# Sixteen transposes of a feed-forward tile placed one by one between 16-bit products

### What does this kernel compute?

```python
# x: (32, 64, 512), 2048 tokens; W_gate, W_up: (1792, 512) fp16; W_down: (512, 1792) fp16
x = layernorm(x + attention(x))
out = cross_attention(x, ctx)             # its output is divided by its norm below
x = layernorm(x + out / norm * g * sqrt(64))
gate = x @ W_gate.T
up   = x @ W_up.T
h = silu(gate) * up
x = layernorm(x + h @ W_down.T)
```

### Which lines change?

The four transposes that spread the norms of half a tile no longer follow the 16 gate and up products of a chunk as a burst. One stands after each of four products inside the up half of chunks 2 and 4 (before: after chunks 1 and 3). The eight transposes of x stand in the same way inside chunks 11 and 12, instead of behind chunk 13. The work of VectorE and ScalarE that goes with them moves back by one chunk.

```diff
                 def iteration(t, last):          # ScalarE
                     for f in range(FC):
-                        if f == 6:
+                        if f == 7:
                             roots(t + 2)
...
                 def iteration(t, first, last):   # VectorE
                     for f in range(FC):
                         gated(t, f)
-                        if not last and f in (1, 3):
-                            add(t + 1, f // 2)
-                        if f == 3:
+                        if not last and f in (2, 4):
+                            add(t + 1, f // 2 - 1)
+                        if f == 4:
...
-                        if f == 6:
+                        if f == 7:
                             norm_terms(t + 2)
...
-                        if f == 7 and not first:
+                        if f == 8 and not first:
                             finish(t - 1)
...
-                def spread_norms(t, p):
-
-                    pe.wait_ge(wide_ready, 2 * t + p + 1)
-                    pe.wait_ge(scaled_done, 2 * t + p)
-                    for n in range(DC):
-                        ins = pe.transpose(norm_bank[:, P * n:P * n + P],
-                                           inv_wide[:, p, n, :, :].rearrange("p b c -> p (b c)"), ident[:, :])
-                    ins.then_inc(norm_done, 1)
-
-                def transposes(t, p):
-                    pe.wait_ge(x2_ready, 2 * t + p + 1)
-                    for n in range(DC):
-                        ins = pe.transpose(T(p)[:, P * n:P * n + P], x2[:, p, P * n:P * n + P], ident[:, :])
-                    ins.then_inc(t_done, 1)
-
-                def gate_up(t, f):
+                def spread_norm(t, p, n):
+
+                    if n == 0:
+                        pe.wait_ge(wide_ready, 2 * t + p + 1)
+                        pe.wait_ge(scaled_done, 2 * t + p)
+                    ins = pe.transpose(norm_bank[:, P * n:P * n + P],
+                                       inv_wide[:, p, n, :, :].rearrange("p b c -> p (b c)"), ident[:, :])
+                    if n == DC - 1:
+                        ins.then_inc(norm_done, 1)
+
+                def transpose_x(t, p, n):
+                    if n == 0:
+                        pe.wait_ge(x2_ready, 2 * t + p + 1)
+                    ins = pe.transpose(T(p)[:, P * n:P * n + P], x2[:, p, P * n:P * n + P], ident[:, :])
+                    if n == DC - 1:
+                        ins.then_inc(t_done, 1)
+
+                def gate_up(t, f, between=None):
+
...
                                 ins = pe.matmul(GU(f)[:, TOK * k:TOK * k + TOK], w[:, cc, fs], part[:, cc, :],
                                                 start=(cc == 0 and r == 0), stop=(cc == DC - 1 and r == 1))
+                                if between is not None and k == 1 and r == 0:
+                                    between(cc)
                     ins.then_inc(gu_done, 1)
...
                     for f in range(FC):
-                        gate_up(t, f)
-                        if not last and f in (1, 3):
-                            spread_norms(t + 1, f // 2)
+                        if not last and f in (2, 4):
+                            gate_up(t, f, lambda n: spread_norm(t + 1, f // 2 - 1, n))
+                        elif not last and f in (FC - 3, FC - 2):
+                            gate_up(t, f, lambda n: transpose_x(t + 1, f - (FC - 3), n))
+                        else:
+                            gate_up(t, f)
                         if f >= 2 and f < FC - 1:
                             down_product(t, f - 2)
-                    if not last:
-                        for p in range(2):
-                            transposes(t + 1, p)
                     for f in range(FC - 3, FC):
                         down_product(t, f)
```

### What does the profiler show before the change?

The page is one execution under the profiler, slowest core; times in us unless marked ns, Lnnn a source line. Parts: engine busy times, 40 slices in busy tenths (PEclk is TensorE's granted clock), DMA queues, the critical chain, the costliest instruction groups (busy, mean ns, idle before and its releaser), DMA issues. The chain is left out here.

```text
span 1121.7 us, 24292 instructions
## 1 busy us (share of the span) xinstructions
PE 1069.0 (95%) x8672; PEld 793.0 (71%) x8672; DVE 681.7 (61%) x1358; ACT 554.8 (49%) x1147; POOL 427.5 (38%) x412
## 2 busy tenths in 40 slices
PE   5999999999997879999999999999799999999996
PEld 5578678668665657777777777777577777777774
DVE  3553553553555758888888888888635444443533
ACT  4423423423434656777777776776234343434332
POOL 4412412412414435555555555554222222222222
PEclk9999999999998889999999999999899999999999
DMA  7221021021020452222111122210000000000001
GB/s 231 52 56 37 19 56 37 19 56 37 19 47 13 111 188 48 57 63 47 47 47 47 47 48 62 49 47 10 1 1 1 19 19 19 0 19 19 19 1 38
DMA packets 47609, 49.12 MB, mean 44 GB/s; under 512 B 21728, under 2 KB 31712, under 8 KB 47584
## 3 DMA queue, kind: packets, MB, share of 16 engines
q1 hardware_dynamic: 47584, 48.78, 16.7%
HBM read 31.99 MB, written 4.19 MB: 32 GB/s over the span
## 5 line engine op out<-in xcount | busy, mean ns | idle before, releaser
L712 POOL TENSOR_TENSOR e<-e,q_inv 128x512 f32<-128x512 f32 x128 | 131.0, 1045 | 83.8 <-DVE q_inv L876 81.5
L1258 POOL TENSOR_TENSOR h_lo<-h,h_hi 128x256 f16<-128x256 f32 x112 | 75.1, 671 | 222.5 <-ACT h_hi L1291 221.7
L219 POOL TENSOR_TENSOR prob<-prob,neg_max 128x512 f32<-128x512 f32 x64 | 66.5, 1043 | 225.9 <-DVE neg_max L378 225.9
L1379 DVE TENSOR_TENSOR h<-ps_c,gate 128x256 f32<-128x256 f32 x112 | 47.1, 421 | 160.8 <-ACT gate L1287 160.5
L1287 ACT ACTIVATE gate<-ps_c 128x256 f32<-128x256 f32 x112 | 43.0, 384 | 190.8 <-PE ps_c L1452 190.7
L1066 PEld LDWEIGHTS ps_b<-ident,e 128*128 128x128 f32 x1024 | 120.9, 142 | 21.7 <-POOL e L712 1.9
L1066 PE MATMUL ps_b<-ident,e 128*128 128x128 f32 x1024 | 134.6, 275 | 1.4 <-POOL e L712 1.3
L1452 PE MATMUL ps_c<-x2T_hi,wg 128*128 128x256 f16 x448 | 104.9, 274 | 3.3 <-DVEq L1321 3.3
L1452 PE MATMUL ps_c<-x2T_lo,wg 128*128 128x256 f16 x448 | 104.8, 274 | 0.0
L1452 PE MATMUL ps_c<-x2T_hi,wu 128*128 128x256 f16 x448 | 104.7, 274 | 0.0
L1452 PE MATMUL ps_c<-x2T_lo,wu 128*128 128x256 f16 x448 | 104.6, 274 | 0.0
(11 more groups left out here) (171 smaller groups left out, 2451.4 us busy)
## 6 DMA issues: line engine op xcount, KB each, us to landing
c_raw<-in_ctx SPq DMA_DIRECT2D x32, 256.0 KB, 3.9
x_raw<-y SPq DMA_DIRECT2D x64, 128.0 KB, 2.3
xT<-in_xT SPq DMA_DIRECT2D x8, 512.0 KB, 3.5
xb<-in_x SPq DMA_DIRECT2D x8, 512.0 KB, 3.5
k_diag<-kT SPq DMA_DIRECT2D x64, 64.0 KB, 2.4
ctxT<-in_ctxT SPq DMA_DIRECT2D x32, 128.0 KB, 2.4
out<-result SPq DMA_DIRECT2D x8, 512.0 KB, 2.8
wg<-in_wgT SPq DMA_DIRECT2D x1, 1792.0 KB, 8.0
```

Of the source, the lines that this page charges most:

```text
L219: pool.tensor_tensor(scores, scores, neg_max[:, s % 4, :].unsqueeze(2).broadcast_to([P, HC, L]), ALU.add).then_inc(shift_done, 1)
L712: pool.tensor_tensor(es, es, q_inv[:, n, b, :].unsqueeze(2).broadcast_to([P, XH, HW]), ALU.mult)\
L1258: pool.tensor_tensor(h_lo[:, f, :], h[:, f % 2, :], h_hi[:, f, :], ALU.subtract).then_inc(h_ready, 1)
```

### How fast was the old version?

| quantity | value |
| --- | --- |
| median of three runs | 1121.86 us |
| profiled execution, span | 1121.7 us |
| PE busy | 1069.0 us (95%) |
| PEld / DVE / ACT / POOL busy | 71% / 61% / 49% / 38% |
| gate and up products (L1452), 4 x 448 | 274 ns mean of one |
| down products (L1462), 2 x 224 | 379 ns mean of one |
| norm transposes (L1435), 56 | 273 ns mean of one |
| transposes of x (L1442), 56 | 272 ns mean of one |

### What was expected?

TensorE was taken to set the pace: 0.87 us of x transposes paid earlier, with the tile's end 3.42 instead of 3.46 us, adds 0.83 us a tile, 5.8 us in seven, giving 1127.7 us, range 1122.5 to 1131.5.

### What happened to the run time?

The edit cost 0.55% of the run time.

The changed kernel takes 1127.57 us (median of five runs, 1126.04 to 1129.96), the kernel before 1121.86 us (five runs, 1119.97 to 1123.82). The ratio is 1.0055, with a 95% interval from 1.0039 to 1.0070: slower by 5.7 us.

The account below looks back on a forecast made before the run.

Parts of the forecast that it names:

- a lone transpose at 0.10 to 0.11 us: Norm transposes on TensorE: one placed singly among 16-bit products costs 0.10 to 0.11 us, so scattering them leaves their cost.
- the end of the last tile: Every tile should end like the last: second chunk's down products 1.69 us later, 3.42 us in all, against 3.46 before.
- 0.83 us a tile, 5.8 us in seven: Transposes of x, 0.87 us, paid earlier and the tile's end 3.42 instead of 3.46 us: each tile grows by 0.83 us.
- the other engines have room: Shifted norm work on the other engines is ready long before its users; no added time was claimed.
- the place behind the last product is free: Behind a tile's last gate and up product, the eight x transposes cost nothing: the second down product's load waits for h_lo.
- The strongest way to the other side: Lone transpose between 256-column products costs some 0.04 us, weight loads hidden: -0.27 us a tile, about 1120 us; chance faster 0.08.

### Why was the prediction right?

The main cause: the change took eight transposes of x a tile, 0.87 us, out of a place where they cost next to nothing, and put them where each costs its full step. That made a tile 0.84 us longer and the kernel 5.7 us slower. Directly behind the last gate and up product of a tile TensorE can do only one chunk's down products (0.87 us); the next chunk's need the low part of h, which reaches it through ScalarE, VectorE and GpSimd 1.69 us after that product. The burst stood in the difference. With it put back there alone, and the norm transposes still scattered, the kernel took 1122.3 us and a tile 38.38 us, the numbers of the kernel before; with the transposes as two bursts of four ahead of the last gate and up product it took 1127.3 us and 39.21 us a tile, the numbers of the changed kernel (1127.6 and 39.22). With the transposes scattered in pairs between the first down products, but behind the last gate and up product, it took 1123.4 us and 38.56 us a tile: most of the loss is gone there too, and the 0.18 us a tile that are left were not foreseen. So the place decides, and whether they stand singly does not.

Point by point:

- The prediction priced a lone transpose at 0.10 to 0.11 us, from the last of a burst, which a 16-bit product followed 0.10 us later. Measured: each starts 0.11 us after a product, and the next product 0.11 us after it. Moving the norm transposes changed nothing, since a tile took 38.38 us with them as bursts and scattered, when x had its burst back.
- It took the end of the last tile, which has no transposes, as the picture of every tile after the change: 1.69 us to the second chunk's down products and 3.42 us to the next tile. Measured: 1.69 and 3.43 us, with 0.66 us of idleness at each.
- It summed 0.87 us paid earlier less 0.04 us gained at the end to 0.83 us a tile, 5.8 us in seven. Measured: 0.84 us a tile (0.87 less 0.03), and 5.85 us for the feed-forward. The forecast was 1127.7 us and the time 1127.57 us; that they lie closer than the runs scatter (1126.04 to 1129.96) is luck, the agreement per tile is not.
- It held that the other engines have room for the norm work that moves back by one chunk. Measured: with this work still moved and only the burst of x put back, a tile took 38.38 us as before.
- That the place behind the last product is free was argued from one wait. Eight more transposes a tile put there in the changed kernel showed it: 1127.5 us, for 6.1 us of added work on TensorE, while its waits for the low part of h fell from 5.3 to 0.7 us. By the trace they cost 0.03 us a tile, so the place is free but for that.
- The strongest way to the other side, a lone transpose at 0.04 us because the weight loads hide behind 256-column products, would have given 1120 us. The load for a lone transpose does start with the product ahead of it (PEld at 837.42 us, the product at 837.41), but the transpose still takes its 0.11 us step, as in a burst, where the loads run beside the matmuls too.

The Trainium skill, page "TensorE: Matmul & The Clock Gate", section "Back-to-back issue gap", gives N / 2.4 + 2.5 ns as the gap of an isolated matmul of N columns at the full clock, which is 216 ns for 512 and, as an estimate from it, 109 ns for 256. This case's traces have these values as steps in a stream of weight loads and matmuls: the down products are 0.216 us apart and the 16-bit products 0.109 us. For such a stream the same section of the Trainium skill gives a sustained 131 ns for 512 columns; the 0.216 us here differ from it, and the measurement decides. The same page of the Trainium skill, section "PE-mode transpose", tells of about 275 ns for a 128x128 transpose in one kernel's context; the profile's mean for the float32 ones here is 272 ns, and yet one costs 109 ns, its step in the stream.

### What carries over to other kernels?

An engine at 95% busy can still have places where work is free: look behind the last independent product of a tile for the next instruction that waits for another engine, and count the time from one to the other. Work that stands there is not overhead, and moving it elsewhere, even into a perfect stream, costs all of it; so before a burst is broken up, look at what the instruction right behind it waits for. Filler for such a gap should not hold up an engine on the chain that ends the gap: with the transposes spread out between the down products a tile lost 0.18 us again, by its timeline because ScalarE got them late.

### What did the runs show of the hardware?

- A float32 transpose with 128 moving columns takes the same step as a 16-bit product with 256, 0.109 us, in a burst and alone, and a change between the two kinds on TensorE costs nothing that the trace shows: 16 products and four scattered transposes keep to 0.11 us from start to start.
- The idle time that the profile shows is less than what the wait costs. In the changed kernel the gap from start to start is 843.02 - 841.98 = 1.04 us, where 0.22 us is the step, so 0.82 us are lost; the profile shows 0.66 us, since it draws a down product 0.38 us long.
- Idle gaps of 0.66 us, one a tile, left the clock alone: over three whole tiles of the changed kernel the granted clock was 1.00, its level of 2.4 GHz, as in three of the kernel before. The stretches of both (window, its length, busy us and instructions of PE, PEld, DVE, ACT and POOL, granted clock, DMA share, GB/s), first of the changed kernel:

```profile
841.33:880.55 39.22, 38.56 (x298) 28.97 (x296) 17.73 (x38) 14.75 (x34) 10.47 (x16) 1.00 0.04 14
```

and of the kernel before, where PE has no idle time in a tile at all:

```profile
881.62:920.00 38.38, 38.38 (x298) 29.02 (x296) 17.69 (x39) 14.76 (x36) 10.51 (x16) 1.00 0.04 14
```
